# Expert blocks in plain 32 bit products, and sixteen gathered blocks kept

## What was changed

The weights of all eight experts are loaded once into buffers of their own and used as they are. High and low parts fall away: the copies and subtractions that made them, and two of three products. The operands of the remaining product are of type F32 instead of F32R. The ring of gathered blocks has 16 places instead of 6.

```diff
-Y_RING, W_RING, C_RING, R_RING = 6, 3, 5, 4
+Y_RING, C_RING, R_RING = 16, 5, 4
...
-        gu = sb("gu", [P, W_RING, DC, 2 * F])
-        dn = sb("dn", [P, W_RING, FC, D])
-        guh = sb("guh", [P, E, DC, 2 * F], F32R)
-        gul = sb("gul", [P, E, DC, 2 * F], F32R)
-        dnh = sb("dnh", [P, E, FC, D], F32R)
-        dnl = sb("dnl", [P, E, FC, D], F32R)
+        gu = sb("gu", [P, E, DC, 2 * F])
+        dn = sb("dn", [P, E, FC, D])
         yb = sb("yb", [P, Y_RING, 2 * D])
-        yh = sb("yh", [P, 3, D], F32R)
-        yl = sb("yl", [P, 3, D], F32R)
-        hmh = sb("hmh", [P, 2, F], F32R)
-        hml = sb("hml", [P, 2, F], F32R)
+        yh = sb("yh", [P, 3, D])
+        hmh = sb("hmh", [P, 2, F])
...
                 for e in range(E):
-                    u = e % W_RING
-                    if e >= W_RING:
-                        sp.wait_ge(w_lo, e - W_RING + 1)
-                    sp.dma_start(gu[:, u], d["guT"][e].rearrange("(c p) f -> p c f", p=P)).then_inc(ex_in[u], 16)
-                    sp.dma_start(dn[:, u], d["dnT"][e].rearrange("(c p) f -> p c f", p=P)).then_inc(ex_in[u], 16)
+                    sp.dma_start(gu[:, e], d["guT"][e].rearrange("(c p) f -> p c f", p=P)).then_inc(ex_in, 16)
+                    sp.dma_start(dn[:, e], d["dnT"][e].rearrange("(c p) f -> p c f", p=P)).then_inc(ex_in, 16)
...
-                for e in range(E):
-                    u = e % W_RING
-                    pool.wait_ge(w_hi, e + 1)
-                    pool.tensor_tensor(gul[:, e], gu[:, u], guh[:, e].bitcast(F32), ALU.subtract)
-                    pool.tensor_tensor(dnl[:, e], dn[:, u], dnh[:, e].bitcast(F32), ALU.subtract).then_inc(w_lo, 1)
...
-                        last = three(pe, ps[i % 2][:], (yh[:, i % 3, chunk], yl[:, i % 3, chunk]),
-                                     (guh[:, bass.ds(e, 1), c, :], gul[:, bass.ds(e, 1), c, :]), c == 0, c == DC - 1)
+                        last = pe.matmul(ps[i % 2][:], yh[:, i % 3, chunk], gu[:, bass.ds(e, 1), c, :],
+                                         start=(c == 0), stop=(c == DC - 1))
...
-                        last = three(pe, ps[6 + i % 2][:, 0:D], (hmh[:, i % 2, chunk], hml[:, i % 2, chunk]),
-                                     (dnh[:, bass.ds(e, 1), c, :], dnl[:, bass.ds(e, 1), c, :]), c == 0, c == FC - 1)
+                        last = pe.matmul(ps[6 + i % 2][:, 0:D], hmh[:, i % 2, chunk], dn[:, bass.ds(e, 1), c, :],
+                                         start=(c == 0), stop=(c == FC - 1))
...
-                pe.wait_ge(w_lo, E)
+                pe.wait_ge(ex_in, 32 * E)
```

More of the change, by code:

```diff
@@ L961, in experts @@
         (wo_in, gw_in, at_turned, at_ready, o_ps, h_ready, var_ready, sd_ready, xn_ready, y_turned, y_taken,
-         lg_ps, lg_max, ex_ready, f_ready, rank_ps, tab_ready, tab_ps, idx_ready, eid_ready, w_hi, w_lo, rows_in,
-         blk_turned, yh_ready, yl_ready, up_ps, sg_ready, hm_ready, hm_turned, hmh_ready, hml_ready, dn_ps, res_ready,
+         lg_ps, lg_max, ex_ready, f_ready, rank_ps, tab_ready, tab_ps, idx_ready, eid_ready, rows_in,
+         blk_turned, yh_ready, up_ps, sg_ready, hm_ready, hm_turned, hmh_ready, dn_ps, res_ready,
          fin_ready, sum_ready, dve_step, const2, pool_step, gw_zero, gw_ready, lg_raw, lg_taken, prim_ready) = (sem(n) for n in (
@@ L966, in experts @@
              "y_turned", "y_taken", "lg_ps", "lg_max", "ex2_ready", "f_ready", "rank_ps", "tab_ready", "tab_ps",
-             "idx_ready", "eid_ready", "w_hi", "w_lo", "rows_in", "blk_turned", "yh_ready", "yl_ready", "up_ps",
-             "sg_ready", "hm_ready", "hm_turned", "hmh_ready", "hml_ready", "dn_ps", "res_ready", "fin_ready", "sum_ready",
+             "idx_ready", "eid_ready", "rows_in", "blk_turned", "yh_ready", "up_ps",
+             "sg_ready", "hm_ready", "hm_turned", "hmh_ready", "dn_ps", "res_ready", "fin_ready", "sum_ready",
              "dve2_step", "const2", "pool2_step", "gw_zero", "gw_ready", "lg_raw", "lg_taken", "prim_ready"))
-        ex_in = [sem(f"ex_in{u}") for u in range(W_RING)]
+        ex_in = sem("ex_in")
         y_in = [sem(f"y_in{u}") for u in range(Y_RING)]
@@ L1157, in turn_block @@
                     if i >= 2:
-                        pe.wait_ge(yl_ready, i - 1)
+                        pe.wait_ge(yh_ready, i - 1)
                     for c in range(DC):
@@ L1169, in up @@
                 def up(i, e):
-                    pe.wait_ge(yl_ready, i + 1)
+                    pe.wait_ge(yh_ready, i + 1)
                     if i >= 2:
@@ L1183, in turn_hidden @@
                     if i >= 2:
-                        pe.wait_ge(hml_ready, i - 1)
+                        pe.wait_ge(hmh_ready, i - 1)
                     for c in range(FC):
@@ L1189, in down @@
                 def down(i, e):
-                    pe.wait_ge(hml_ready, i + 1)
+                    pe.wait_ge(hmh_ready, i + 1)
                     j = i - 2
@@ L1235, in _ @@
             def _(act):
[L1236 to L1241, removed]
                 def deviation(n):
@@ L1292, in _ @@
                         act.activation(attT[:, c, n * W:(n + 1) * W], ps[m % 4][:], ACT.Copy).then_inc(at_ready, 1)
-                high_weights(0)
                 deviation(0)
-                high_weights(1)
                 deviation(1)
                 take_tokens(0)
-                high_weights(2)
                 deviation(2)
                 take_tokens(1)
-                high_weights(3)
                 deviation(3)
                 take_tokens(2)
-                high_weights(4)
                 take_tokens(3)
@@ L1309, in _ @@
                 act.activation(R["ex"][:], R["lg"][:], ACT.Exp).then_inc(ex_ready, 1)
-                for e in range(5, E):
-                    high_weights(e)
                 high_tokens(0)
@@ L1472, in expert_map @@
                     did(dve.tensor_scalar(V["to"][:], V["c"][:], -1.0, float(E), ALU.mult, ALU.add))
[L1474 to L1478, removed]
                 def gated(i):
@@ L1485, in gated @@
                     dve.tensor_tensor(hm[:, i % 2, :], sg[:, i % 2, :], ps[i % 2][:, F:2 * F], ALU.mult).then_inc(hm_ready, 1)
[L1487 to L1491, removed]
                 def finish(i):
@@ L1539, in _ @@
                 owners(0)
-                low_tokens(0)
-                low_tokens(1)
                 for i in range(N_BLOCKS + 5):
@@ L1544, in _ @@
                         gated(i)
[L1545 to L1548, removed]
                     if K_BLOCKS + 2 <= i < N_BLOCKS + 2:
```

## What the kernel has to compute

```python
h = tok(x); h = h + attn(layernorm(h))
x = layernorm(h).reshape(-1, 256)
probs = softmax(x @ gate_weight.T)
top_w, top_i = top_k(probs, 2)            # then normalised, and rerouted by expert_map
gu = einsum('nh,efh->enf', x, gate_up_proj)    # 256 -> 2 x 256, for each expert
g, u = split(gu, 2)
y = einsum('enf,ehf->enh', silu(g) * u, down_proj)
out = h + einsum('ne,enh->nh', combine, y)
```

## The kernel as it stood

| what | value |
| --- | --- |
| median time | 866.58 us |
| the profiled execution's own time; its span | 861.73 us; 860.0 us |
| busy share of the span: PE, DVE, ACT, POOL | 86%, 59%, 43%, 39% |
| start of the experts' part; last transfer of the output | 599 us; 850 us |
| in the loop, mean of one: three products up (512 columns), as recorded | 462, 410, 413 ns |
| three products down (256 columns), as recorded | 329, 286, 286 ns |
| ScalarE in the loop, mean of one: silu, token copy, hidden copy, weighted result | 385, 381, 387, 475 ns |
| VectorE in the loop, mean of one: low tokens, gate, low hidden, finish, total | 420, 421, 416, 476, 421 ns |
| longest wait of GpSimd in the loop, for the first results in HBM | 13.8 us |

### Profiler output for the unedited kernel

One profiled execution on the slowest core, in us unless ns is written; L12 is line 12 of the kernel. 1 busy time (PEld: TensorE's weight loads), 2 busy tenths in 40 slices (PEclk: granted clock), 3 DMA queues, 4 the chain that ended last, 5 costly groups with the idle time before them and its releaser, 6 DMA issues. The chain is left out here.

```text
span 860.0 us, 19950 instructions
## 1 busy us (share of the span) xinstructions
PE 737.4 (86%) x6888; PEld 588.7 (68%) x6888; DVE 504.7 (59%) x1479; ACT 373.7 (43%) x910; POOL 334.9 (39%) x675
## 2 busy tenths in 40 slices
PE   5377899999999999999999999999747699988771
PEld 3356677777777777778777777777617588876550
DVE  0946465755855755756746747772759454344442
ACT  2133255555555455555555555545441235432220
POOL 0200046155155155155165165112345423246664
PEclk9597599999999999999999999999965699998996
DMA  8000000000000000000000000000770435433331
GB/s 267 13 0 1 1 1 2 3 2 2 2 2 2 2 2 2 3 2 2 2 2 2 2 2 2 2 3 15 234 257 0 122 94 147 123 92 115 119 101 36
DMA packets 27645, 38.26 MB, mean 44 GB/s; under 512 B 7611, under 2 KB 20032, under 8 KB 27552
## 3 DMA queue, kind: packets, MB, share of 16 engines
q0 software_dynamic: 5888, 17.18, 7.1%
q1 hardware_dynamic: 17440, 15.61, 5.7%
q10 hardware_dynamic: 4224, 4.19, 1.6%
HBM read 27.67 MB, written 10.22 MB: 44 GB/s over the span
## 5 line engine op out<-in xcount | busy, mean ns | idle before, releaser
L726 ACT ACTIVATE prob<-sc 128x512 f32<-128x512 f32 (+3 forms) x384 | 176.0, 490 | 138.6 <-PE sc L594 126.1
L759 POOL TENSOR_SCALAR_AFFINE_SELECT prob<-prob 128x128 f32<-128x128 f32 x256 | 70.3, 292 | 267.5 <-ACT prob L726 265.3
L803 DVE CUSTOM_DVE_ANT_0 mxp<-mxp,mask_qk 128x512 f32<-128x512 f32 (+3 forms) x256 | 121.3, 514 | 54.6 <-PE mxp L573 54.3
L569 PE MATMUL mxp<-khi,qhi 48*128 48x512 f32 (+3 forms) x384 | 146.6, 382 | 3.1 <-DVE qlo L791 1.5
L590 PE MATMUL sc<-qhi,khi 50*128 50x512 f32 (+3 forms) x384 | 145.2, 378 | 1.8 <-DVE qhi L834 1.7
L573 PE MATMUL mxp<-khi,qlo 48*128 48x512 f32 (+3 forms) x384 | 134.5, 350 | 0.0
L571 PE MATMUL mxp<-klo,qhi 48*128 48x512 f32 (+3 forms) x384 | 134.0, 349 | 0.0
L592 PE MATMUL sc<-qlo,khi 48*128 48x512 f32 (+3 forms) x384 | 132.9, 346 | 0.0
L594 PE MATMUL sc<-qhi,klo 48*128 48x512 f32 (+3 forms) x384 | 132.2, 344 | 0.0
L806 DVE TENSOR_REDUCE pmax<-mxp 128x1 f32<-128x512 f32 x128 | 85.9, 687 | 38.5 <-PE mxp L573 38.1
L632 PE MATMUL acc<-prob,vst 128*32 128x128 f32 x2304 | 106.6, 277 | 0.0
(11 more groups left out here) (243 smaller groups left out, 1599.1 us busy)
## 6 DMA issues: line engine op xcount, KB each, us to landing
gu<-in_guT SPq DMA_DIRECT2D x8, 512.0 KB, 5.4
rows_r<-att SPq DMA_DIRECT2D x23, 128.0 KB, 2.7
xT<-in_xT SPq DMA_DIRECT2D x4, 512.0 KB, 6.2
xin<-in_x SPq DMA_DIRECT2D x4, 512.0 KB, 9.9
dn<-in_dnT SPq DMA_DIRECT2D x8, 256.0 KB, 5.6
rows_y<-att ACTq DMA_DIRECT2D x4, 512.0 KB, 3.3
rows_y<-h ACTq DMA_DIRECT2D x4, 512.0 KB, 6.4
yb<-rows_y,gidx POOLq DMA_INDIRECT x46, 3.6
```

Of the source, the lines that this page charges most:

```text
L569: pe.matmul(out, qhi[own, r, q], khi[own, r, keys], start=True, stop=False)
L726: act.activation(prob[:, u, lo:W], sc[u % BANKS][:, lo:W], ACT.Exp, scale=SCALE).then_inc(exp_done, 1)
L759: pool.affine_select(out=block, in_=block, compare_op=ALU.is_ge, fill=0.0, base=0, pattern=[[1, P]], channel_multiplier=-1).then_inc(causa ...
L803: dve.tensor_tensor_reduce(out=chunk, in0=chunk, in1=mask_qk[:, W - w:W], scale=1.0, scalar=LOWEST, op0=ALU.add, op1=ALU.max, accum_out=ro ...
```

## Timing with the edit

Run time went down by 3.1%.

The changed kernel takes 838.57 us (median of 4 runs, 838.03 to 840.61), the kernel before 865.74 us (4 runs, 863.95 to 866.58). The ratio is 0.9693, with a 95% interval of 0.9669 to 0.9718: faster by 27 us.

What follows compares the result with a forecast made beforehand. The prediction held the loop's first half bound by TensorE, its second by GpSimd's indirect transfers. Savings of 16, 14 and 14 us gave 866 - 44, and a few more from the shorter first half: 818 us, 798 to 840 in 8 of 10 cases.

Steps and rivals of the forecast that it cites:

- the side that was forecast: Whole kernel: faster than the kernel before, chance 0.94; within 0.3% 0.02, slower 0.04.
- about 4 that the shorter first half was to free: Whole kernel: "a few more" us saved beyond the 44, from what the shorter first half of the block loop frees.
- The gathers moved ahead of the first results: Second half of block loop: sixteen blocks kept move ten gathers ahead, leaving 53 issues at 1.43 us; 14 us saved.
- The splitting taken off GpSimd and ScalarE ahead of the loop: Norm and routing: without weight splitting on GpSimd and ScalarE, VectorE's slowed instructions get shorter; 14 us saved.
- The first half of the loop shorter by 16 us: First half of block loop: TensorE falls to 1.85 us a block, 2.1 us taken; some 16 us saved over 23 blocks.
- ScalarE nearly level at 2.1 us a block: First half of block loop: ScalarE's four activations, 1.63 us and gaps, nearly level with TensorE; 2.1 us a block taken.
- The two terms set against the gain, without a number: Against the gain: VectorE's second placement no longer hidden behind TensorE, and a lower clock on a less busy TensorE; unsized.
- VectorE's second placement: Against the gain: this VectorE work would no longer be hidden behind TensorE; no size given.
- The strongest way to a slower kernel: Both loop halves: 512-column plain product costs twice, TensorE needs 3.2 us a block, near 872 us; slower had chance 0.04.

## Looking back

### Why the prediction's range held, and which of its terms failed

The time, 838.57 us, lay within the range of 798 to 840 us and on the side that was forecast, but the forecast itself was 818. The time is 1.4 us inside the bound, and the slowest of the four runs, 840.61 us, is outside it: the range held because it was wide, and in part by luck, since one term came out larger than forecast. The main cause of the measured gain is the longer ring of gathered blocks: with the ring alone put back to six places the changed kernel took 856.99 us, 18.4 of the 27 us. The second cause is that the weights are no longer split: with only the splitting put back it took 849.93 us, 11.4 us more. The plain products themselves gain nothing: put alone into the kernel before, they made it 868.55 us against 865.6, 2.9 us slower. 18.4 + 11.4 - 2.9 are 26.9 us, and 27.2 were measured. That the three add up so well is no proof: the first two were taken out of the changed kernel and the third put into the kernel before, and the runs behind each of the three medians lie 6 to 9 us apart. What VectorE's subtractions in the loop cost, which the change removes too, was not run by itself.

By stages, 48 us were forecast: 16 in the first half of the loop, 14 in the second, 14 ahead of it, and about 4 that the shorter first half was to free. The profiled executions show 29.5: 3.3 lost in the first half, 19.9 and 13.2 gained in the other two, and 0.3 lost at the end. With the first half the 4 us fell away as well.

- **The gathers moved ahead of the first results: right, a little small.** Forecast were 14 us from ten issues of GpSimd fewer after the first results are back. The issues are 53 instead of 63, and the stretch from the first read of results to the last write shrank from 91.0 to 71.2 us, by 19.9. Ten issues at the 1.34 us that one now takes on average are 13.4 us. The remaining 6.5 are the shorter gaps of the others: 1.44 us from issue to issue became 1.34, and with half of TensorE's columns left out 1.28. In this stretch GpSimd waited 13.9 us for VectorE's results before the change, 5.5 with it, and 12.1 with the ring alone back at six places. So the ring gives the shorter gaps too, and nearly all of the 19.9 us: the changed kernel with six places needed 89.1 us there.
- **The splitting taken off GpSimd and ScalarE ahead of the loop: right.** Forecast 14 us, measured 13.2 us between the profiled executions. Of these, 11 are shown to be the splitting's, 7.8 of them ahead of the routing and 3.3 in it; 2.4 go with a higher clock of TensorE in the routing of one execution. The mechanism is in the timelines: a VectorE product with two operands in SBUF took 2.32 us beside a GpSimd subtraction and 0.29 without one. In the normalisation, where the prediction showed no row, four products with one large operand each took 4.43 us beside two subtractions and 1.38 without. The Trainium skill (GPSIMD Engine Reference, Specifications) says that GpSimd shares its SBUF interfaces with VectorE, and names VectorE's instructions with two SBUF inputs and those in a 2-port mode as the ones that contend. The traces agree for two inputs, and a reduction, with one input, took its 0.29 us beside a subtraction as without one. Whether the slowed products with one large operand ran in a 2-port mode, no row here shows.
- **The first half of the loop shorter by 16 us: wrong, it became 3.3 us longer. This is the step that failed.** The prediction took TensorE's work for a block from a plain product of 256 columns at 3.69/16 = 0.23 us, and came to 1.85 us a block. The 16 in the row of the trace from which that was read are records and not products: four tiles with two chunks each are 8 products, and each plain 32 bit product is two records. So one costs 0.46 us, and at 512 columns 0.86 us (1.71 us for two), against 0.23 us for one with rounded operands. One plain product costs 3.7 times a rounded one, and it replaces only three: TensorE needs 3.0 us a block now, where it needed 2.8 to 2.9. With plain products put alone into the kernel before, the first half took 89.5 instead of 85.6 us. With half of the columns left out, which makes TensorE's work about what the prediction took it for, it took 60.9 us and the kernel 808.29 us, 30 us less: the price of the product covers more than the 20 us that are missing against the forecast. The Trainium skill (FP8 and Floating Point Precision, TensorE Precision Notes) gives true FP32 as four passes through the array; the 0.86 against 0.23 us, 3.7 times, come near it.
- **ScalarE nearly level at 2.1 us a block: too high.** With half of TensorE's columns left out a block took 1.75 us, with ScalarE's work as it was.
- **The two terms set against the gain, without a number: neither came into play.** The clock was to fall on a less busy TensorE, but TensorE did not become less busy: its granted clock was 1.00 in every stretch from 680 to 800 us. VectorE's second placement was to stand no longer behind TensorE; it falls between 680 and 690 us, where TensorE was busy 9.65 of 10 us.
- **The strongest way to a slower kernel, near 872 us if a plain product costs twice what was taken: its condition came true, its time did not.** A plain product does cost twice that. But TensorE's block is 3.0 and not 3.2 us, and the second half had been held by GpSimd at 91.0/23 = 4.0 us a block, so that a TensorE at 3.0 us could cost nothing there; the gain of the ring stayed. The 872 us did not follow from the prediction's own numbers either: with 0.4 us more in each of 23 blocks, 9 us, and 14 us each gained ahead of the loop and by the ring, 866 becomes 847.

### What to carry to other kernels

A count of records is not a count of operations: divide a stretch of the timeline by the products that the source issues in it before taking a price from it. Where one engine issues transfers of several kinds in program order and has to wait for a barrier, count what it still has to issue behind the barrier; a longer ring moves work into the idle time ahead of it (in the loop of the kernel before GpSimd waited 40.2 us for TensorE to free a place) and pays by the issue. And split a change with several parts by its stages: here one part gave 18 us, one 11, and the one that named the change took 3 back. It may have made room for the others, since the high and low parts of the weights held 2 x (8 x 2 x 512 + 8 x 2 x 256) x 4 bytes, 96 KB of each partition, by their declarations; that the longer ring would not fit beside them, no run shows.

### What the runs showed that was not expected

A plain 32 bit product is recorded as two matmuls, each of which holds TensorE for 0.43 us at 512 columns with the clock granted in full; a product with rounded operands of the same size is one record, which holds it for 0.23 us. A VectorE product that began beside a GpSimd subtraction of 128x1024 ended only with it (2.42 us instead of 0.29). And with the same source lines ahead of the experts' part, that part began between 599.2 and 605.1 us; in the two executions compared first, TensorE's granted clock from 40 to 60 us was 0.97 in the one and 0.82 in the other. That spread of 5.9 us is larger than the 2.9 us that the plain products cost.
